# Adding gathered source rows to edge features inside the indirect DMA, in a three-layer GNN kernel

## The diff under test

In layers 0 to 2 the gather of the source rows no longer writes into `got`: it writes into the `ea` buffer that holds the edge features, with addition as the operation of the transfer. So it waits for the features to have landed, and it no longer waits for an addition three chunks before. VectorE's addition and its semaphore are gone, and relu waits for the gathers. The last stage gathers into `got` as before.

```diff
                 if l == LAYERS and c >= RING:
                     pool.wait_ge(tile_sum, tiles_through(n - RING))
-                elif n >= RING:
-                    pool.wait_ge(msg_add, n - RING + 1)
+                elif l < LAYERS:
+                    pool.wait_ge(ea_in[k], 16 * slot_chunks(n))
                 rows = H_flat[l]
                 for u in range(SIZES[c]):
                     t = STARTS[c] + u
-                    pool.indirect_dma_start(got[k][:, u, :], None, rows, bass.IndirectOffsetOnAxis(src_i[:, t:t + 1], 0),
-                                            bounds_check=rows.shape[0] - 1, oob_is_err=False).then_inc(src_in[k], 16)
+                    if l < LAYERS:
+                        pool.indirect_dma_start(ea[k][:, u, :], None, rows, bass.IndirectOffsetOnAxis(src_i[:, t:t + 1], 0),
+                                                bounds_check=rows.shape[0] - 1, oob_is_err=False, compute_op=ALU.add).then_inc(src_in[k], 16)
+                    else:
+                        pool.indirect_dma_start(got[k][:, u, :], None, rows, bass.IndirectOffsetOnAxis(src_i[:, t:t + 1], 0),
+                                                bounds_check=rows.shape[0] - 1, oob_is_err=False).then_inc(src_in[k], 16)
...
-            def add_edge_attr(l, c):
-                n = l * NSC + c
-                k = n % RING
-                rows = slice(0, SIZES[c])
-                dve.wait_ge(src_in[k], 16 * slot_tiles(n))
-                dve.wait_ge(ea_in[k], 16 * slot_chunks(n))
-                dve.tensor_tensor(ea[k][:, rows, :], ea[k][:, rows, :], got[k][:, rows, :], ALU.add).then_inc(msg_add, 1)
...
-                    if t == -1:
-                        add_edge_attr(l, 0)
-                    if 0 <= t < TILES - 2 and t + 2 == STARTS[CHUNK_OF[t + 2]]:
-                        add_edge_attr(l, CHUNK_OF[t + 2])
...
             def relu_msg(l, c):
                 n = l * NSC + c
                 k = n % RING
-                act.wait_ge(msg_add, n + 1)
+                act.wait_ge(src_in[k], 16 * slot_tiles(n))
                 act.activation(ea[k][:, 0:SIZES[c], :], ea[k][:, 0:SIZES[c], :], ACT.Relu).then_inc(msg_up, 1)
```

More of the change, by code:

```diff
@@ L198, in gnn_kernel @@
         dst_in = sems("dst_in"); src_in = sems("src_in", RING); ea_in = sems("ea_in", RING)
-        msg_add = sem("msg_add"); msg_up = sem("msg_up"); tile_sum = sem("tile_sum"); inj_up = sem("inj_up"); tot_up = sem("tot_up")
+        msg_up = sem("msg_up"); tile_sum = sem("tile_sum"); inj_up = sem("inj_up"); tot_up = sem("tot_up")
         z_row_up = sem("z_row_up"); mix_up = sem("mix_up"); cross_sum = sem("cross_sum"); put_done = sems("put_done")
```

## The program it belongs to

```python
for l in range(3):
    msg = relu(h[src] + edge_attr)                 # what the change touches
    agg = segment_sum(msg, dst, num_segments=n)
    z = (1.0 + eps[l]) * h + agg
    u = z @ W1[l] + b1[l]
    u = relu(gamma[l] * (u - mean(u)) * rsqrt(var(u) + BN_EPS) + beta[l])
    h = relu(u @ W2[l] + b2[l])
# then: a linear layer over all h, a residual and a layer norm,
# one more gather, segment sum and matmul without edge features, and a second layer norm
```

## The kernel as it stood

| what | value |
|---|---|
| time, median of 3 runs | 2767.56 us (2763.9 to 2769.71) |
| profiled execution | 2772.2 us, its span 2770.4 us |
| busy share of the span | PE 86%, PEld 62%, DVE 44%, ACT 46%, POOL 44% |
| chain that ended last | PE 62%, DVE 9%, issue 9%, DMA 8%, POOL 4%, ACT 4% |
| gather-and-sum stages | about 25 to 400, 867 to 1034 and 1486 to 1650 us |
| 900 to 960 us (layer 1), DMA share | 0.96 to 1.01, at 264 to 268 GB/s |
| 900 to 960 us, PE busy in each 20 us | 18.3 to 18.9 us |
| addition L613 | x48, median 1072 ns |
| gather L450 | x392, 1.0 to 1.1 us each as a rule, 0.3 us between two |
| load of 256 KB into `ea`, issue to landing (L328) | 3.2 us |

### One profiled run, no edit

The page is one execution under the profiler, slowest core; times in us unless marked ns, Lnnn a source line. Parts: engine busy times, 40 slices in busy tenths (PEclk is TensorE's granted clock), DMA queues, the critical chain, the costliest instruction groups (busy, mean ns, idle before and its releaser), DMA issues.

```text
span 2770.4 us, 45549 instructions
## 1 busy us (share of the span) xinstructions
PE 2373.2 (86%) x13073; PEld 1720.5 (62%) x13073; DVE 1223.1 (44%) x4746; ACT 1277.7 (46%) x2483; POOL 1210.4 (44%) x1201
## 2 busy tenths in 40 slices
PE   4788887999997988999997989999999997666653
PEld 4787784555555984555555875666666665655553
DVE  3655562333332552333332552444444444566664
ACT  0222234666663335666662324444444443466674
POOL 6655527742123777741114777712111112567311
PEclk8989998999998988999999989999999998888998
DMA  7888966887777966887778966766666665444464
GB/s 229 266 270 253 284 202 200 294 280 250 259 255 240 266 179 222 292 273 257 250 260 244 266 171 210 241 206 212 203 201 212 197 208 166 124 130 144 132 205 133
DMA packets 478666, 615.71 MB, mean 222 GB/s; under 512 B 54619, under 2 KB 245134, under 8 KB 478422
## 3 DMA queue, kind: packets, MB, share of 16 engines
q1 hardware_dynamic: 440790, 540.70, 60.5%
q0 software_dynamic: 37632, 72.11, 9.1%
HBM read 335.13 MB, written 282.50 MB: 223 GB/s over the span
## 4 chain that ended last, share of the span: by engine, by line
PE 62%; DVE 9%; issue 9%; DMA 8%; POOL 4%; ACT 4%; SPq 3%; POOLq 0%; DVEq 0%; ACTq 0%
PE ps L953 17%; PE ps L947 16%; PE ps L972 7%; PE ps L877 5%; PE ps L939 4%; DMA y_rows<-row 3%; PE ps L961 3%; DMA z<-z_rows 3%; PE ps L915 3%; POOL z_rows L475 2%; PE ps L1018 2%; DVE ystat L776 2%; PE ps L1029 2%; ACT row L1146 1%; DVE ea L613 1%
## 5 line engine op out<-in xcount | busy, mean ns | idle before, releaser
L467 POOL DMA_INDIRECT hd<-z_rows,dst_i x294 | 293.4, 998 | 990.9 <-DMA z_rows<-z_new 908.9
L947 PE MATMUL ps<-zT,w 128*128 128x512 f32 x1176 | 558.6, 598 | 4.2 <-ACT zT L1077 4.2
L953 PE MATMUL ps<-vT,w 128*128 128x512 f32 x1176 | 553.3, 593 | 0.0
L1084 ACT ACTIVATE vT<-ps,bn_bias,bn_scale 128x512 f32<-128x512 f32 x588 | 457.1, 777 | 70.0 <-PE ps L947 46.3
L1099 ACT ACTIVATE hT<-ps,b_c 128x512 f32<-128x512 f32 x294 | 202.0, 687 | 619.5 <-PE ps L953 619.5
L684 DVE COPY row<-ps 128x512 f32<-128x512 f32 x196 | 135.6, 692 | 618.0 <-PE ps L961 618.0
L947 PEld LDWEIGHTS ps<-zT,w 128*128 128x128 f32 x1176 | 224.5, 191 | 286.3 <-issue 279.2
L877 PE MATMUL ps<-xg 128*128 128x129 f32 (+1 forms) x2352 | 327.8, 287 | 27.9 <-DMA xg<-h_rows 27.9
L475 POOL DMA_INDIRECT z_rows<-hd,put_i x294 | 287.8, 979 | 106.4 <-issue 98.8
L877 PEld LDWEIGHTS ps<-xg 128*128 128x128 f32 (+1 forms) x2352 | 304.2, 203 | 28.8 <-DMA xg<-h_rows 28.8
L953 PEld LDWEIGHTS ps<-vT,w 128*128 128x128 f32 x1176 | 200.8, 191 | 140.5 <-issue 140.5
(11 more groups left out here) (139 smaller groups left out, 3986.6 us busy)
## 6 DMA issues: line engine op xcount, KB each, us to landing
z_rows<-z_new SPq DMA_DIRECT2D x392, 256.0 KB
z<-z_rows SPq DMA_DIRECT2D x392, 256.0 KB
h_cols<-hT SPq DMA_DIRECT2D x196, 256.0 KB, 2.7
h_rows<-row SPq DMA_DIRECT2D x196, 256.0 KB
xg<-h_rows SPq DMA_DIRECT2D x196, 256.0 KB
y_rows<-row SPq DMA_DIRECT2D x98, 256.0 KB
got<-h_cols SPq DMA_DIRECT2D x98, 256.0 KB, 2.7
ea<-h_cols SPq DMA_DIRECT2D x98, 256.0 KB, 3.2
```

The costliest lines, as they stand in the source:

```text
L467: pool.indirect_dma_start(hd[:, t, :], None, rows, bass.IndirectOffsetOnAxis(dst_i[:, t:t + 1], 0), bounds_check=rows.shape[0] - 1, oob_is ...
L947: pe.matmul((psU0, psU1)[c][:, :], w1[:, c * D:(c + 1) * D], zT[n % 2][:, :], start=True, stop=True).then_inc(u_up, 1)
L953: last = pe.matmul(psH[:, :], w2[:, c, :], vT[n % 2][:, c, :], start=c == 0, stop=c == 1)
L1084: act.activation(vT[n % 2][:, c, :], (psU0, psU1)[c][:, :], ACT.Relu, bias=bn_bias[:, c:c + 1], scale=bn_scale[:, c:c + 1]).then_inc(v_up, 1)
```

## On the chip

Change in run time: +3.6%.

| | before | after |
|---|---|---|
| median | 2765.73 us (2761.65 to 2769.71, 4 runs) | 2867.55 us (2857.56 to 2872.41, 4 runs) |
| ratio | 1 | 1.0364, 95% interval 1.0331 to 1.0396 |
| span of the profiled execution | 2770.4 us | 2855.7 us |

A forecast was written before the change was run, and what follows sets the result against it. A two-chunk loop of load, gathers, relu and tile was to bound layers 1 and 2, at 10.0 us a chunk. With 9.6 + 3 - 5 = about +7.5 us each and about +5 in layer 0: 2790 us, range 2762 to 2835.

The forecast's parts named there:

- the price of the accumulation: Gathers of layers 1 and 2: reading what they add to, on DMA engines with little room, makes 9.8 us a chunk 10.0.
- GpSimd's room: Layers 1 and 2: seven gathers of about 1.3 us (9.3) are one term in a two-chunk loop of 19.6 us.
- The first gather's wait for its features: Start of the stage, layers 1 and 2: the first chunk's gathers now wait for its features, 3 us lost a layer.
- The late puts: Stage end, layers 1 and 2: GpSimd's puts start 9.6 us later behind its last gather, a delay paid in full.
- The gain on the chain from VectorE's addition: Layers 1 and 2: one addition a chunk leaves the chain, up to 12 us a layer; 12 x 0.45 = 5 taken.
- Layer 0: Sum stage of layer 0, bound by stores and SyncE's queue: later puts cost about +5 us.
- The rival: Layers 1 and 2 at 9.4 us a chunk, accumulation free, no loss in layer 0: about 2760 us; chance of faster 0.17.

## Review

### Why the prediction was wrong

The kernel became slower by 3.6%, 2867.55 us where 2790 (2762 to 2835) had been forecast. The main cause: with addition in the transfer, each gather occupies GpSimd for 1.55 us instead of about 1.03 us (medians of the gathers in layers 1 and 2: 1548 and 1034 ns), and in layers 1 and 2 GpSimd had no spare time. With only the accumulation put into the kernel before, its waits, order and VectorE's additions kept, it took 2864.46 us against 2767.43: a ratio of 1.0342 (1.0322 to 1.0362), where the whole change had 1.0364 (1.0331 to 1.0396). With the whole change and only the accumulation taken out again it took 2792.79 us. The failed step of the prediction is the price of the accumulation: 0.2 us a chunk, looked for in the DMA engines. What it cost was GpSimd's time, 2.6 us a chunk in layer 1. Run by run:

| kernel | median us | added by the step |
|---|---|---|
| before | 2767.43 | |
| and gathers wait for the features | 2808.12 | +40.7 |
| and no addition on VectorE, gathers into the feature buffer | 2792.79 | -15.3 |
| and the gathers accumulate (the change) | 2867.55 | +74.8 |
| only the gathers accumulate, all else as before | 2864.46 | (+97.0 from before) |

The changed kernel was timed in another set of runs, in which the kernel before took 2765.73 us. The price of a step depends on the rest: accumulation added 97.0 us to the kernel before and 74.8 to the kernel with the waits of the change. A gather that is late anyway hides part of the wait: GpSimd's waits for features came to 18.7 us from 880 to 1017 us with plain gathers and to 0.6 us from 880 to 1049 us with accumulating ones.

**GpSimd's room (missed).** The prediction named TensorE, busy for 94% of layer 1's sum stage, and DMA engines at 96 to 99%, and took GpSimd's seven gathers of 1.3 us as one term in a loop with room. Of the tiles before the change this was right: from 890 to 1020 us VectorE waited for matmuls and relus and never for a gathered row. But GpSimd had nothing to spare beside them, as the windows view of before shows (window, length, busy us and count for PE, PEld, DVE, ACT, POOL, then granted clock, DMA share, GB/s):

```profile
900.00:960.00 60.00, 55.89 (x491) 54.94 (x490) 35.62 (x129) 19.80 (x46) 47.19 (x43) 1.00 0.98 266
```

POOL is busy for 47.2 of 60 us, but each of its 43 gathers also has 0.30 us before it that the profile puts down to no releaser: 47.2 + 43 x 0.30 = 60.1. From 890 to 1060 us its waits before the gathers were these and nothing else that counts:

```profile
POOL got L450 <- issue: 25.9, 85, 0.3
```

So GpSimd was full as well. Its 44% of the whole span say nothing of this, since in the dense stages it mostly waits. After the change the same window reads:

```profile
900.00:960.00 60.00, 48.42 (x392) 47.66 (x391) 23.67 (x96) 15.54 (x36) 50.86 (x31) 0.91 0.88 204
```

Only 31 gathers in 60 us, 50.9 + 31 x 0.30 = 60.2, so GpSimd is still full; TensorE, the DMA engines and VectorE all have more room than before. The pace is set by the issue of gathers: GpSimd waited 0.6 us for features from 880 to 1049 us, and ScalarE's relu of each chunk waited for the gathered rows.

**The price of the accumulation (the term that was mis-sized).** The prediction looked for it only in the DMA engines and allowed 0.2 us a chunk, 10.0 instead of 9.8. Measured were 13.32 us a chunk in layer 1. Seven gathers at their mean of 1.62 with 0.30 between them are 13.4, so this is the issue. Of the 3.3 us a chunk above the forecast, 2.6 are the accumulation (with plain gathers a chunk took 10.74) and 0.7 the rest of the loop. The 3.3 us in each of 12 periods are 40 us a layer and about 80 us in both; from the forecast 2790 to the measured 2867.55 it is 78 us. The sentence that no row priced the accumulation was right; the range, whose top was 2835, should have drawn the consequence, because a gather's issue was a duration that the change altered on an engine without slack.

That the DMA engines were not what made the gathers longer is read from two places: their share fell from 0.98 to 0.88 with fewer bytes moved, and in 1036 to 1046 us, with a DMA share of 0.61, the six gathers still had a median of 1548 ns. Each accumulating gather made 144 packets where a plain one made 32 (37632 packets for the 1176 indirect transfers before, 112 more for each of the 294 after). More packets to write fits a longer issue, but no run changed the number of packets alone, so that link is argued, not shown. By the Trainium skill, page "DMA: Bandwidth & Descriptors", section "SWDGE vs HWDGE vs iDMA", the descriptors of GpSimd's transfers are computed by a program on a core of GpSimd. A gather that holds GpSimd for 1.55 us at a DMA share of 0.61 as well as of 0.88 agrees with that.

**The first gather's wait for its features (right).** Forecast were 3 us. GpSimd's first gather of layer 1 started 6.1 us after SyncE's first load of the layer's weights before (874.49 - 868.36) and 9.2 us after it in the change (864.48 - 855.28). The first relu came 4.6 us later against the same load, since the gathers behind the wait are longer too.

**The late puts (right in size where it stands).** GpSimd's puts of changed rows stand behind its last gather. The prediction said that they would start 9.6 us later against the last feature load, because that gather now waits for this load, and that the delay would be paid in full. In layer 1 they started 5.3 us ahead of the load before and 4.8 us behind it after, 10.1 us later. From that load to the first load of z it took 24.05 us before and 33.7 after (1049.10 to 1082.84), 9.7 us more in layer 1, and 9.2 more in layer 2 (33.3 against 24.1). With the change and plain gathers it is 33.3 us as well, so the wait is enough for it; with accumulation and no wait it was 29.3 us, so the slower gathers would lengthen it by themselves, and in the change the two do not add up.

**The gain on the chain from VectorE's addition (too large).** The prediction took a loop over two chunks, from feature load through gathers and relu to the tile, as the new limit: 10.0 us a chunk with the 0.2 for the accumulation, 5 us gained a layer. With plain gathers in the changed order the chunk took 10.74 us instead of 10.36, a loss of 4.5 us over twelve periods. Taking the addition away was worth 15.3 us in the whole kernel, as the runs with and without it show, but the wait for the features took more than that: with the wait alone a chunk took 11.03 us. The late gathers show as waits of ScalarE for gathered rows in the run with plain gathers, 12.7 us in all between 890 and 1017 us, up to 4.0 at once.

**Layer 0 (forecast +5, not seen).** With the change in layer 0 alone the ratio was 1.0004 (0.9986 to 1.0021), which is -4 to +6 us; a loss of 5 is not excluded. The stretch from the last feature load to the first load of z did grow, from 29.3 us (399.58 to 428.90) to 33.7 (391.20 to 424.90), by the 4.4 us that the forecast meant, but the last feature load came 8.4 us earlier. It came earlier in all four traces in which layer 0's gathers wait for features (at 382.2 to 391.2 us, against 398.5 and 399.6 in the two without that wait), which speaks for a gain from the wait; but two traces with the same layer 0, those of the whole change and of the change in layer 0 alone, differ by 9.0 us in it. So its size stays open.

**The rival.** The prediction's strongest way to a faster kernel needed an accumulation that costs nothing and tiles that keep up with TensorE at 9.4 us a chunk. Neither held: the accumulation cost 74.8 us, and with plain gathers a chunk took 10.74 us and the kernel was still slower than before by 0.73% (0.45 to 1.01).

### What to carry to other kernels

Before moving an operation from one engine into a transfer, look at the engine that issues the transfer in the stage where it acts: its busy time plus the gap before each of its instructions, against the window, not its share of the span. Here GpSimd was full at a busy share of 79%, each accumulating gather cost it half a microsecond more, and taking 1 us of VectorE off each chunk made the chunk 3 us longer. A transfer that adds to loaded data also has to wait for that load, which takes away the head start of its gathers and puts whatever stands behind them in the queue, here the puts, later: the wait alone cost 41 us here.

### What was not expected of the hardware

An indirect gather of 128 rows of 512 B took GpSimd 991 ns at least as a copy and 1534 ns at least with addition, over all layers and at any load seen. The packets of one such gather went from 32 to 144 for the same bytes.

VectorE's addition of two SBUF operands held GpSimd up. In the kernel before, in 11 of the 13 chunks of seven tiles of layer 1, the gather beside the addition took about twice its time (1.81 to 2.04 us). GpSimd's timeline and VectorE's, layer 1, before:

```profile
989.58 1.03 POOL L450 DMA_INDIRECT got<-h_rows,src_i  x1 [0.30 <-issue]
990.91 2.04 POOL L450 DMA_INDIRECT got<-h_rows,src_i  x1 [0.30 <-issue]
993.26 1.00 POOL L450 DMA_INDIRECT got<-h_rows,src_i  x1 [0.30 <-issue]
```

```profile
991.01 1.07 DVE L613 TENSOR_TENSOR ea<-ea,got 128x896 f32<-128x896 f32 x1
```

Without the additions, in the run of plain gathers into the feature buffers, the longest gather of layers 1 and 2 was 1452 ns; with them it was 2041, and 2042 in the run that added only the wait. By the Trainium skill, page "SBUF — State Buffer", section "Who interferes with whom", a VectorE instruction with two SBUF inputs contends with a GpSimd instruction that reads SBUF; a gather takes its row numbers from SBUF, and the 2.04 us agree. The same section infers that such an instruction does not hold up the writing of DMA descriptors; for these gathers the measurement says that it held up the transfer's issue. So taking the addition away from plain gathers gave GpSimd up to 1 us a chunk, which may be part of the 15.3 us, and the accumulation took back 7 x 0.52 = 3.6 us. Accumulating gathers were held up less often: with accumulation put into the kernel before, beside 24 additions of layers 1 and 2 four gathers took 2.34 to 2.86 us and the others 1.55 to 2.04. Why is open.

TensorE also lost clock: in the window of 900 to 960 us the granted clock was 1.00 before and 0.91 after, where TensorE had to wait for up to 5.3 us for the first tile of a chunk. Behind such a wait, of 4.5 us up to 948.55, the granted clock was 0.50 (1.2 GHz, the lower level) from 950.00 to 951.60 and 1.00 from 953.70 on. The eight matmuls of a node group took 1.76 us, and 1.06 us one tile later:

```profile
951.72 1.76 PE L869 MATMUL ps<-xg 128*128 128x129 f32 x8
...
953.77 1.06 PE L869 MATMUL ps<-xg 128*128 128x129 f32 x8
```

No run separates what this cost. In this stretch the relus waited for gathered rows, so TensorE did not set the pace.
